# P turned over DRAM instead of on TensorE, Q and K moved in pairs, and a new order inside each unit of attention

## The diff under test

The four transposes of P on TensorE and ScalarE's copy of them are dropped. VectorE turns P by blocks, DMA writes it to DRAM and reads it back into the layout that P·V takes, as it was done for Q and K. Q and K are now written and read for both units of a sequence at once. P·V moves from unit u-3 to u-5, the scores from u-2 to u-3, V from u to u-1. Inside a unit TensorE now makes V's product between P·V and the scores; ScalarE makes the K copies and V's copy before the exponentials, where they came behind them; VectorE takes the maximum of the scores after K's turn, where it came before the norm's last steps. The drain of each pass is two units longer. Numbers of steps and units in the router's parts move along and are left out here.

```diff
-    q_moved, k_moved = (nc.dram_tensor(f"{n}_moved", (2, P, 512), F32).ap() for n in "qk")
+    q_moved, k_moved = (nc.dram_tensor(f"{n}_moved", (P, 1024), F32).ap() for n in "qk")
+    p_moved = nc.dram_tensor("p_moved", (2, P, 512), F32).ap()
...
-                DRAIN = 7 if route else 4
+                DRAIN = 9 if route else 6
...
+                    def send_pair(blocks, turned, last, moved, sent):
+
+                        wait(sp, turned, last + 1)
+                        sp.dma_start(moved, blocks.rearrange("p j s h r -> p (j s h r)")).then_inc(sent, 16)
+
+                    def pair_read(q):
+
+                        wait(sp, q_packed, q.b * 2)
+                        wait(sp, s_mm, q.b * 2)
+
+                    def fetch_pair(q, moved, sent, to, landed):
+
+                        wait(sp, sent, (q.b + 1) * 16)
+                        by_quadrant = moved.rearrange("(i c) (j x) -> j c i x", i=4, j=4)
                         for part in range(4):
-                            sp.dma_start(to[part * 32:part * 32 + 32, m.s, :, :, :].rearrange("p i a b -> p i (a b)"),
-                                         by_quadrant[part]).then_inc(landed[m.s], 16)
+                            sp.dma_start(to[part * 32:part * 32 + 32].rearrange("p i s h r -> p i (s h r)"),
+                                         by_quadrant[part]).then_inc(landed, 16)
+
+                    def send_p(m):
+
+                        wait(sp, p_turned, m.u + 1)
+                        sp.dma_start(p_moved[m.s], p_blocks.rearrange("p j h r -> p (j h r)")).then_inc(p_sent, 16)
+
+                    def fetch_p(m, pair, odd):
+
+                        wait(sp, p_sent, (m.u + 1) * 16)
+                        by_quadrant = p_moved[m.s].rearrange("(i c) (j x) -> j c i x", i=4, j=4)
+                        for part in range(4):
+                            if part == 3 and pair:
+                                if odd:
+                                    wait(sp, k_here, (pair.b + 1) * 64)
+                                else:
+                                    pair_read(pair)
+                            sp.dma_start(pT[part * 32:part * 32 + 32, m.s, :, :, :].rearrange("p i h r -> p i (h r)"),
+                                         by_quadrant[part]).then_inc(p_here[m.s], 16)
...
+                        if there(u, 4):
+                            send_p(Quad(it, n - 4))
+                        if n % 2 == 0 and seq(it, here - 1).there:
+                            send_pair(q_blocks, q_turned, u - 1, q_moved, q_sent)
...
+                        pair = seq(it, here - 1)
+                        fetched = n % 2 == 0 and pair.there
+                        if there(u, 4):
+                            fetch_p(Quad(it, n - 4), pair if pair.there else None, n % 2)
+                        elif fetched:
+                            pair_read(pair)
+                        elif pair.there:
+                            wait(sp, k_here, (pair.b + 1) * 64)
+                        if n % 2 == 0:
+                            if fetched:
+                                fetch_pair(pair, q_moved, q_sent, q_parts, q_here)
+                                fetch_pair(pair, k_moved, k_sent, kT, k_here)
+                        elif seq(it, here - 3).there:
+                            store(seq(it, here - 3))
+                        if n == 1 and there(u, 4):
+                            store_ew(it - 1)
+                            if there(u):
+                                load_ew(it)
+                        if n % 2 == 1 and there(u):
+                            send_pair(k_blocks, k_turned, u, k_moved, k_sent)
...
                             wait(pe, k_scaled, u)
                             three(ps_k[:, :], [(cT_h[:, s, c, :], cT_l[:, s, c, :], wk_h[:, c, wc], wk_l[:, c, wc])
                                                for c in range(NCC)], True, True).then_inc(k_mm, 1)
+                        if there(u, 5):
+
+                            m = Quad(it, n - 5)
+                            wait(pe, p_here[m.s], (m.before + 1) * 64)
+                            wait(pe, v_out, u - 4)
+                            wait(pe, o_lo, u - 5)
+                            for h in range(4):
+                                c = slice(h * P, (h + 1) * P)
+                                mm = pe.matmul(ps_o[:, c].rearrange("p (i r) -> p i r", i=4), v_sb[:, (n - 5) % VB, c],
+                                               pT[:, m.s, :, h, :], start=True, stop=True)
+                            mm.then_inc(o_mm, 1)
+                        if there(u, 1):
+
+                            q, quad = seq(it, (n - 1) // 2), (n - 1) % 2
+                            wv = slice(quad * 512, (quad + 1) * 512)
+                            weights(u - 1, UP_TO_V)
+                            wait(pe, v_out, u - 1)
+                            three(ps_v[:, :], [(cT_h[:, q.s, c, :], cT_l[:, q.s, c, :], wv_h[:, c, wv], wv_l[:, c, wv])
+                                               for c in range(NCC)], True, True).then_inc(v_mm, 1)
                         if there(u, 3):
 
-                            wait(pe, pt_out, u - 2)
-                            wait(pe, v_out, u - 2)
-                            wait(pe, o_lo, u - 3)
-                            four(lambda c: pe.matmul(ps_o[:, c], v_sb[:, (n - 3) % VB, c], pT[:, c],
-                                                     start=True, stop=True)).then_inc(o_mm, 1)
-                        if there(u, 2):
-
-                            m = Quad(it, n - 2)
-                            wait(pe, q_packed, u - 1)
-                            wait(pe, k_here[m.s], (m.before + 1) * 64)
-                            wait(pe, exp_done, u - 2)
+                            m, q = Quad(it, n - 3), seq(it, (n - 3) // 2)
+                            wait(pe, q_packed, u - 2)
+                            wait(pe, k_here, (q.b + 1) * 64)
+                            wait(pe, exp_done, u - 3)
                             for h in range(4):
                                 mm = pe.matmul(ps_s[:, h * P:(h + 1) * P].rearrange("p (i r) -> p i r", i=4),
                                                qT[:, h, :, :].rearrange("p i r -> p (i r)"),
-                                               kT[:, m.s, :, h, :], start=True, stop=True)
+                                               kT[:, :, m.s, h, :], start=True, stop=True)
                             mm.then_inc(s_mm, 1)
-                        if there(u):
-
-                            weights(u, UP_TO_V)
-                            wait(pe, v_out, u)
-                            three(ps_v[:, :], [(cT_h[:, s, c, :], cT_l[:, s, c, :], wv_h[:, c, wc], wv_l[:, c, wc])
-                                               for c in range(NCC)], True, True).then_inc(v_mm, 1)
...
-                        if there(u, 2):
-
-                            wait(pe, p_scaled, u - 1)
-                            wait(pe, pt_out, u - 2)
-                            four(lambda c: pe.transpose(ps_pt[:, c], p_sb[:, c], ident[:, :])).then_inc(pt_mm, 1)
...
-                        if there(u, 2):
-
-                            wait(act, max_step, (u - 1) * 2)
-                            wait(act, pt_mm, u - 2)
-                            wait(act, rden_done, u - 2)
-                            for h in range(4):
-                                c = slice(h * P, (h + 1) * P)
-                                ins = nc.scalar.activation(p_sb[:, c], ps_s[:, c], ACT.Exp, bias=sbias[:, h:h + 1],
-                                                           scale=sscale[:, n % 2, h:h + 1], accum_out=den[:, h:h + 1])
-                            ins.then_inc(exp_done, 1)
                         if there(u):
 
                             wait(act, norm_step, (u + 1) * NORM)
@@ -841,24 +871,31 @@
                                 c = slice(h * P, (h + 1) * P)
                                 ins = nc.scalar.activation(k_sb[:, c], ps_k[:, c], ACT.Copy, scale=rs[:, h:h + 1])
                             ins.then_inc(k_scaled, 1)
-                            wait(act, v_mm, u + 1)
-                            wait(act, o_mm, u - 3)
-                            nc.scalar.activation(v_sb[:, n % VB, :], ps_v[:, :], ACT.Copy).then_inc(v_out, 1)
+                        if there(u, 1):
+                            wait(act, v_mm, u)
+                            wait(act, o_mm, u - 4)
+                            nc.scalar.activation(v_sb[:, (n - 1) % VB, :], ps_v[:, :], ACT.Copy).then_inc(v_out, 1)
+                        if there(u, 3):
+
+                            wait(act, max_step, (u - 2) * 2)
+                            wait(act, p_turned, u - 3)
+                            wait(act, rden_done, u - 3)
+                            for h in range(4):
+                                c = slice(h * P, (h + 1) * P)
```

(150 more changed lines are left out.)

92 lines of the change are left out of this document (33 added, 59 removed).

## The computation

```python
def rmsnorm(x, g, eps=1e-5):
    return x * jax.lax.rsqrt(jnp.mean(jnp.square(x), axis=-1, keepdims=True) + eps) * g

h = _layernorm(x)                                   # (64, 128, 512)
q = rmsnorm((h @ Wq).reshape(64, 128, 16, 128), gq)
k = rmsnorm((ctx @ Wk).reshape(64, 128, 16, 128), gk)
v = (ctx @ Wv).reshape(64, 128, 16, 128)
p = softmax(einsum('bqhd,bkhd->bhqk', q, k) / sqrt(128))
x = x + einsum('bhqk,bkhd->bqhd', p, v).reshape(64, 128, 2048) @ Wo
x = x + moe(_layernorm(x), router_w, w1, w2)        # top 2 of 8, silu(gate) * up
```

## Baseline

| | |
|---|---|
| median of 3 runs | 3766.46 us (3763.88 to 3768.12) |
| profiled execution, its span | 3765.74 us, 3764.0 us |
| busy in the span | PE 3652.9 us (97%), DVE 2242.0 (60%), ACT 2254.3 (60%), POOL 1103.8 (29%) |
| granted TensorE clock, mean | 0.989 |
| first pass, 700 to 1300 us | 448 of the scores' instructions, 8 a unit: 56 units, 10.7 us a unit |
| second pass, 1700 to 2700 us | 95 turns of Q: 10.53 us a unit |
| VectorE's waits there | 55.8 us in 95 for the K copies, 23.1 us in 47 for ps_y |
| VectorE, one logit (L920), one turn (L1000) | 0.69 us, 0.71 us; starts of successors 0.62 and 0.64 us behind |
| behind the second pass, 2800 to 2850 us | PE busy 15.9 us, DVE 28.1 us, PEclk 0.66 |

### One profiled run, no edit

The page is one execution under the profiler, slowest core; times in us unless marked ns, Lnnn a source line. Parts: engine busy times, 40 slices in busy tenths (PEclk is TensorE's granted clock), DMA queues, the critical chain, the costliest instruction groups (busy, mean ns, idle before and its releaser), DMA issues. The chain is left out here.

```text
span 3764.0 us, 83734 instructions
## 1 busy us (share of the span) xinstructions
PE 3652.9 (97%) x20132; PEld 3169.3 (84%) x20133; DVE 2242.0 (60%) x7065; ACT 2254.3 (60%) x9436; POOL 1103.8 (29%) x1054
## 2 busy tenths in 40 slices
PE   7999999999999997999999999999978999999999
PEld 5888888888888875888888888888867999999998
DVE  5555555555555445888888888888883333333333
ACT  6777777777777766777777777777752222222222
POOL 2222222222222211233333333333323333333343
PEclk9999999999999998999999999999998999999999
DMA  6566665665666656555555555555555545555443
GB/s 212 190 192 194 188 192 190 192 195 186 192 190 193 194 172 196 169 184 182 177 184 180 185 174 180 179 186 178 179 178 146 130 84 114 122 119 114 85 73 54
DMA packets 600210, 623.15 MB, mean 166 GB/s; under 512 B 88399, under 2 KB 395599, under 8 KB 600016
## 3 DMA queue, kind: packets, MB, share of 16 engines
q1 hardware_dynamic: 546368, 554.95, 46.6%
q0 software_dynamic: 34336, 67.28, 9.8%
q10 hardware_dynamic: 19440, 0.15, 0.3%
HBM read 336.99 MB, written 288.76 MB: 166 GB/s over the span
## 5 line engine op out<-in xcount | busy, mean ns | idle before, releaser
L1111 POOL TENSOR_TENSOR p_sb<-p_sb,rden 128x512 f32<-128x512 f32 x256 | 267.0, 1043 | 1969.3 <-DVE rden L1050 1969.3
L833 ACT ACTIVATE p_sb<-ps_s,sbias,sscale 128x128 f32<-128x128 f32 x1024 | 455.6, 455 | 255.6 <-DVE sbias L1024 255.6
L659 PE MATMUL ps_q<-slots,xT_h 128*128 128x512 f32 x1024 | 411.7, 402 | 0.1
L659 PE MATMUL ps_y<-slots 128*128 128x512 f32 x1024 | 399.1, 390 | 9.5 <-DVE slots L1029 9.5
L660 PE MATMUL ps_q<-slots,xT_h 128*128 128x512 f32 x1024 | 399.8, 390 | 0.0
L661 PE MATMUL ps_q<-slots,xT_l 128*128 128x512 f32 x1024 | 399.5, 390 | 0.0
L661 PE MATMUL ps_y<-slots 128*128 128x512 f32 x1024 | 399.4, 390 | 0.0
L660 PE MATMUL ps_y<-slots 128*128 128x512 f32 x1024 | 398.4, 389 | 0.0
L861 ACT ACTIVATE pT<-ps_pt 128x512 f32<-128x512 f32 x256 | 153.2, 598 | 401.1 <-PE ps_pt L752 401.1
L1220 POOL DMA_INDIRECT out<-yw,meta x135 | 213.1, 1578 | 478.5 <-DVE yw L1281 445.1
L920 DVE SCALAR_TENSOR_TENSOR ln_room<-x_rows,w_raw 128x512 f32<-128x512 f32 x512 | 338.7, 689 | 2.3
(11 more groups left out here) (170 smaller groups left out, 9855.3 us busy)
## 6 DMA issues: line engine op xcount, KB each, us to landing
k_moved<-k_blocks SPq DMA_DIRECT2D x256, 256.0 KB, 3.0
q_moved<-q_blocks SPq DMA_DIRECT2D x256, 256.0 KB, 2.6
kT<-k_moved SPq DMA_DIRECT2D x1024, 64.0 KB, 2.0
q_parts<-q_moved SPq DMA_DIRECT2D x1024, 64.0 KB, 2.0
slots<-w_parts SPq DMA_DIRECT2D x64, 352.0 KB, 3.8
ln_room<-in_x SPq DMA_DIRECT2D x64, 256.0 KB, 2.8
c_in<-in_ctxT SPq DMA_DIRECT2D x128, 128.0 KB, 2.9
xT_parts<-xT_h SPq DMA_DIRECT2D x64, 256.0 KB, 2.1
```

The source lines that it names most:

```text
L659: pe.matmul(out_, a_h, b_h, start=start and i == 0, stop=False)
L833: ins = nc.scalar.activation(p_sb[:, c], ps_s[:, c], ACT.Exp, bias=sbias[:, h:h + 1], scale=sscale[:, n % 2, h:h + 1], accum_out=den[:, h: ...
L1111: nc.gpsimd.tensor_tensor(heads4(p_sb[:, :]), heads4(p_sb[:, :]), over_heads(rden[:, :]), ALU.mult).then_inc(p_scaled, 1)
```

## A guess before measuring

The prediction took TensorE to bound the first attention pass and VectorE the second after the change. It summed 3766 - 44 (first pass) + 90 (second pass) + 24 (pass ends) = 3836 us, range 3745 to 3890.

## On the chip

The kernel now needs 7.2% more time.

The changed kernel takes 4034.51 us (median of 4 runs, 4033.95 to 4037.33) where the kernel before took 3765.17 us in the same session: a ratio of 1.0717, 95% interval 1.0698 to 1.0735, so 269 us slower. The profiled execution spans 4032.8 us where it spanned 3764.0.

The account below looks back on a forecast made before the run.

Parts of the forecast that it names:

- Term 1: First attention pass: TensorE sets the time and loses P's transposes, 0.35 us a unit over about 124 full units, -44 us.
- the 0.35 that TensorE's rows had promised: TensorE, first pass: predicted saving in us a unit from dropping P's four transposes, after an added switch of operand type.
- Term 2: Second attention pass: P's turn and waits for exponentials make VectorE set the time, +0.7 us a unit, +90 us.
- The 0.9: VectorE, second pass: us taken off a pair for the wait for y, counted as slack.
- The last step down, from 22.9 to 22.5: Second pass: VectorE's pair was estimated at 22.9 us, but 22.5 was counted for the forecast.
- Term 3: End of each pass: the deeper pipeline adds two nearly empty units, estimated at 6 us each, +24 us.
- The strongest way to the other side: Both passes: VectorE's new waits replace slack, TensorE stays the limit, 88 us saved less 24 gives 3702 us; faster 0.22.

## Review

### Why the prediction had the right direction and less than a third of the size

The forecast was slower, 3836 us in a range of 3745 to 3890, against 3766 us before; measured were 4034.5 us, ratio 1.0717. It added three terms to the time before, which are taken in turn.

**The main cause, as measured.** Attention runs in two passes of 128 units, two units (a pair) for each sequence. In the second pass, from its first K product to its last, the time went from 1353.8 to 1545.5 us, 192 of the 269 us lost. VectorE sets it there, and the new order of its and ScalarE's instructions accounts for most of the loss, by waits and by longer instructions that now meet GpSimd's: with that order alone put back (exponentials ahead of the K copies, maximum ahead of the norm's last steps, reciprocal ahead of K's turn), and P still going over DRAM, the second pass took 1373.0 us and the kernel 3843.2. With TensorE's order alone put back the second pass took 1547.5 us, no change.

**Term 1: the first pass gains 44 us, as TensorE sets it and loses P's transposes. Failed.** It took 1307.2 us where it had taken 1292.6, from unit 6 to unit 127. TensorE's work did shrink, it is busy 574 of 600 us instead of 600, but TensorE now waits for the K pair to be read back, 25.5 us in 28 waits in 600 us. The step that failed was to put nothing on the new transfers, on the ground that they have about a unit to land in. They lie in one queue, SyncE's, with those of Q and K. With P's turn cut from 512 columns to 32, so that P's blocks reach that queue about half a microsecond earlier, the wait fell to 5.5 us and the first pass to 1260.4 us: 0.27 us a unit below the kernel before, close to the 0.35 that TensorE's rows had promised. A second buffer for K, which lets its transfer start without waiting for the scores, did not help (wait 16.6 us, against 16.9 with the same first pass and one buffer). So the saving exists, and the way of P, Q and K through VectorE and the queue hides it. SyncE's own waits in that stretch fit the queue: it stands 160 us in 600 before P's send, with Q's and K's reads behind it in order, and none of the waits listed for it is for the scores.

```profile
SPq L573 <- DVE p_blocks L1046: 160.3, 56, 5.5
SPq L585 <- DMA p_moved<-p_blocks: 13.6, 27, 1.0
```

One pair shows the way in full (SyncE's issues and TensorE's scores in the changed kernel; other issues left out). K's blocks had been sent at 991.07, but K's read is issued 11.6 us later. It stands behind P's send at 995.99, three sends more, P's four reads and Q's four, which follow each other with gaps of at most 0.3 us, and TensorE waits for it.

```profile
998.42 2.27 SPq L585 DMA_DIRECT2D pT<-p_moved  x4
1000.80 1.79 SPq L567 DMA_DIRECT2D q_parts<-q_moved  x4
1002.63 1.85 SPq L567 DMA_DIRECT2D kT<-k_moved  x4
...
1008.33 1.16 PE L761 MATMUL ps_s<-kT,qT 128*128 128x128 f32 x8 [1.42 <-DMA kT<-k_moved]
```

In this pair, then, the queue's order holds K back. No run had another order in the queue, so what it costs the first pass stays open.

**Term 2: VectorE sets the second pass, +90 us. Right mechanism, half the size.** For a pair of units the trace gives 1000 us / 95 units x 2 = 21.05 us before and 1000 / 81 x 2 = 24.7 after, where 22.9 was worked out and 22.5 taken. The new terms, per pair: the wait for the exponentials 81.4 / 40.5 = 2.0 us (1.9 forecast); P's turn 2 x 0.64 = 1.3 us (1.3); waits for the K copies shorter by 0.7 (0.5) and for y, the output of Wo, by 0.4 (0.9). The 0.9 was read from one pair: before the change the waits for y came to 23.1 us in 47, 0.5 a pair, so more was taken off than there was. Together the four came to 2.2 us where 1.8 had been forecast. Missing was a term of its own: the router's comparisons, 0.85 us a pair with the mask before and 2.04 after, so 1.2 us, and with them a conversion, 0.17 and 0.53, so 0.4. GpSimd's splits of the context and of expert weights into high and low parts had come to lie on the comparisons. With GpSimd's splits moved into VectorE's wait, the comparisons went back to 182, 205 and 292 ns, the second pass became 59.5 us shorter, and the pair took 1000 / 85 x 2 = 23.5 us, near the 22.9 of the sum. The change moves GpSimd's split of the context from the even to the odd unit, where the choice is made, and that of the expert weights one unit on (lines of the diff that its cut form leaves out); both were costed at nothing. The last step down, from 22.9 to 22.5, had no row behind it and went the wrong way.

The parts, read from runs that undo one at a time: splits moved 59.5 us, P's turn cut 52.8 us, and the order put back 172.5 us. They come to more than the 192 us lost, as they overlap. With the turn cut the comparisons were shorter by 0.35 us a pair. The order put back holds the whole collision, since the choice then also comes when GpSimd is done, and more: the product that finds a token's place took 202 ns, twice a pair, where it took 412 in the changed kernel and 410 in the kernel before, and the conversion 163 instead of 532, together 0.8 us a pair. By the waits listed, a pair lost 2.0 us for the exponentials and got back 0.6 for the K copies and 0.4 for the scores, so about 1.0 us is the waits' part. The three, 1.0 + 1.2 + 0.8, make up the 3.0 us between 24.7 and 1000 / 92 x 2 = 21.7 us. So by this estimate a third of the 172.5 us is waits, and two thirds are instructions that became shorter. For the two beyond the comparisons GpSimd's part is argued from the timeline and not tested: in the unit read GpSimd scales P from 2307.63 to 2308.67 us, and the product, begun at 2308.02, ends at 2308.69.

The trace agrees with the Trainium skill here (SBUF — State Buffer, Who interferes with whom): a VectorE instruction with two inputs in SBUF contends with a GpSimd instruction that reads SBUF, by an exclusive lock on the port pair they share. By the same section an instruction with at most one SBUF input does not contend, outside the modes that use both ports. The comparisons with two SBUF inputs took 523, 568 and 690 ns instead of 182, 206 and 291, the reduction with one kept 286. The mask and the conversion have one input and grew all the same, from 171 to 261 and from 165 to 532 ns; whether they ran in such a mode no run here shows. Read against the change, that rule asks what GpSimd does while the choice runs, and the sum did not ask it.

**Term 3: two more units at the end of each pass, 6 us each, +24 us. Mis-sized by more than half.** The first pass's end grew by 26.7 us, the second's by 35.4, together 62 us, 13 to 18 us a unit. An empty unit was priced as a short one. Part of the growth is work: TensorE was busy 41.1 of 68.9 us in the first pass's end instead of 25.9 of 42.2, and 45.5 of 103.4 instead of 29.9 of 68.0 in the second's, with 40 and 42 matmul records more and mean granted clocks of 0.80 and 0.75 instead of 0.94 and 0.77. The rest, 11.5 and 19.8 us, is idle time, since such a unit is a chain. From one reciprocal to the product of its P it runs through GpSimd's scaling, VectorE's turn, P's send and its reading back, with little other work to fill the wait. In the first pass's end TensorE waits for P's transfer alone up to 6.1 us (waits of 1400 to 1461 us):

```profile
POOL p_sb L1151 <- DVE rden L1101: 35.6, 4, 12.3
ACT slots L853 <- PE ps_o L743: 18.1, 3, 8.2
PE ps_o L743 <- DMA pT<-p_moved: 9.4, 3, 6.1
```

All the runs kept these ends (64.8 to 69.0 and 102 to 105.5 us): neither order, nor K's buffers, nor GpSimd's place bears on them. That the depth is their cause is argued from the chain; a kernel of the old depth with P over DRAM was not tried.

**The strongest way to the other side**, TensorE staying the limit in both passes at 3702 us, did not come: VectorE's new waits are not slack in the second pass, and in the first TensorE has waits of its own.

### What to carry to other kernels

Where two engines are within 15% of each other, work taken from one and given to the other has to be summed along the second one's instruction order, waits included, and with what the engines beside it will then be doing at that moment. An engine that asks another for a result and needs it a few instructions later pays for what these leave uncovered: here 1.3 us behind one logit and 0.7 behind two, 2.0 us in a pair of 24.7. It is free only if enough independent work stands between. A unit added to a pipeline's depth costs at its end the latency of its chain too, and not its busy time alone: here 27 and 35 us for two units, of which 15 and 16 were busy time of TensorE.

### What the hardware showed that was not expected

Three VectorE comparisons on 64 to 128 elements a partition went from 0.68 to 1.78 us together, with the same operands, when GpSimd's elementwise splits ran at the same time, and back when these were moved. A conversion of two elements with one input moved too: 165 ns before, 532 in the changed kernel, 445 with the splits moved and 163 with the order put back; what it met was not tested. And the first pass, with the same instructions in two kernels, took 1307.2 and 1290.1 us, with 25.5 and 16.9 us of waits for one transfer in 600. The four runs of each kernel lie within 3.4 us, so this goes with the kernel and not with the run; its cause is open.
